# Weight chunks issued from ScalarE's queue, and the residual rows fetched earlier in the first layer

## The diff under test

The function `load_weights` and its two calls move from SyncE's program to ScalarE's, at the same places of the schedule. In the first layer ScalarE issues a chunk after the Gelu of the group. The fetches of `xr` stay on SyncE and move from groups 28 to 31 of the first layer to groups 8 to 11.

```diff
-            def load_weights(c):                       # SyncE's program
...
-                sy.wait_ge(*consumed(c - RING))
-                src = w1_s[j] if j < 8 else w2_s[j - 8]
-                sy.dma_start(out=wst[c % RING][:], in_=src.rearrange("p c e -> p (c e)")
-                             ).then_inc(d_ws[c % RING], 16)
...
-                if kind == "first" and k % 4 == 1:
-                    load_weights(16 * gs + k // 4 - 1 + RING)
-                if kind == "second" and k % 8 == 2:
-                    load_weights(16 * gs + 8 + k // 8 - 1 + RING)
...
-                if kind == "first" and k >= 28:
-                    fetch(gs, k - 28)
+                if kind == "first" and 8 <= k < 12:
+                    fetch(gs, k - 8)
...
+            def load_weights(c):                       # ScalarE's program
...
+                if w == 1:
+                    for o in (c - RING, c - 16):
+                        if o < 16:
+                            a.wait_ge(d_sc[o % RING], 16 * (o // RING + 1))
+                a.wait_ge(*consumed(c - RING))
+                src = w1_s[j] if j < 8 else w2_s[j - 8]
+                a.dma_start(out=wst[c % RING][:], in_=src.rearrange("p c e -> p (c e)")
+                             ).then_inc(d_ws[c % RING], 16)
...
                     a.activation(out=hT[:, k * 512:(k + 1) * 512], in_=bank[:, c0:c0 + 512],
                                  func=AF.Gelu, bias=b1col[:, k:k + 1]).then_inc(ac_h, 1)
+                    if k % 4 == 1:
+                        load_weights(16 * b + k // 4 - 1 + RING)
+                elif kind == "second" and k % 8 == 2:
+                    load_weights(16 * b + 8 + k // 8 - 1 + RING)
```

More of the change, by code:

```diff
@@ L585, in store_weights @@
                              ).then_inc(d_sc[c % RING], 16)
-            def load_weights(c):
[L588 to L595, removed]
-                sy.wait_ge(*consumed(c - RING))
-                src = w1_s[j] if j < 8 else w2_s[j - 8]
-                sy.dma_start(out=wst[c % RING][:], in_=src.rearrange("p c e -> p (c e)")
-                             ).then_inc(d_ws[c % RING], 16)
             def store_values(nt):
@@ L1167, in load_v @@
                             ).then_inc(d_vl[n % 2], 16)
+            def load_weights(c):
+                if not 16 <= c < 16 * NW:
+                    return
+                w, j = divmod(c, 16)
+                if w == 1:
[6 more added lines that the diff above has]
+                             ).then_inc(d_ws[c % RING], 16)
             def exp_block(m, kb, unit):
```

## The program it belongs to

```python
# x: 32 x 2048 x 1024 f32; 16 heads of 64; causal softmax
x = x + attn(layernorm(x), W_DQ, W_UQ, W_DKV, W_UKV, W_QR, W_KR, W_O, q_norm_w, k_norm_w)
h = gelu(layernorm(x) @ w1 + b1)      # w1: 1024 x 4096
x = x + h @ w2 + b2                   # w2: 4096 x 1024
```

## Baseline

| what | before |
|---|---|
| time, median of 3 runs | 4513.16 us (4508.88 to 4516.3) |
| time of the profiled execution | 4505.91 us |
| its span on the slowest core | 4504.0 us |
| TensorE (PE) busy | 3801.3 us, 84% |
| ScalarE (ACT) busy | 2007.0 us, 45% |
| VectorE (DVE) busy | 1949.7 us, 43% |
| GpSimd (POOL) busy | 1134.3 us, 25% |
| chain that ended last, by engine | PE 62%, DVE 9%, DMA 8%, ACT 8%, issue 7%, SP's queue 3% |
| bytes in SP's queue and in ACT's queue | 504.55 MB and 83.90 MB |

### Profiler output for the unedited kernel

How to read it: one execution, slowest core, us unless ns; L and a number is a source line. 1 busy time by engine, 2 the same in 40 slices (tenths; PEclk the granted TensorE clock), 3 DMA queues, 4 the chain that set the end, 5 groups by cost and what they waited for, 6 DMA issues and landing times.

```text
span 4504.0 us, 85634 instructions; the slowest of 8 cores (4479.0 to 4504.0 us)
## 1 busy us (share of the span) xinstructions
PE 3801.3 (84%) x30679; PEld 1943.7 (43%) x30679; DVE 1949.7 (43%) x2466; ACT 2007.0 (45%) x2944; POOL 1134.3 (25%) x750
## 2 busy tenths in 40 slices
PE   2467798899788988899878989899978999989978
PEld 1223444444345443444435444444444545444446
DVE  3351544635325363663325354463432446365410
ACT  2344345454343545455443544545434454544421
POOL 4341232212423232121124232231232323102010
PEclk6578999999899999999989999999989999999999
DMA  4669986565667675566477677656566766644334
GB/s 94 114 145 198 192 193 168 133 167 130 153 173 196 190 161 163 141 142 169 106 187 190 193 170 158 157 138 174 127 155 186 191 174 167 172 122 134 126 116 150
DMA packets 701279, 711.40 MB, mean 158 GB/s; under 512 B 495844, under 2 KB 610564, under 8 KB 668104
## 3 DMA queue, kind: packets, MB, share of 16 engines
q1 hardware_dynamic: 609480, 504.55, 44.0%
q0 software_dynamic: 54528, 117.46, 11.3%
q10 hardware_dynamic: 36864, 83.90, 7.0%
HBM read 504.45 MB, written 117.44 MB: 138 GB/s over the span
## 4 chain that ended last, share of the span: by engine, by line
PE 62%; DVE 9%; DMA 8%; ACT 8%; issue 7%; SPq 3%; POOL 1%; ACTq 1%; DVEq 0%; POOLq 0%
PE ps_f L928 15%; PE ps_f L901 10%; PE ps_t L901 10%; PE ps_s L780 7%; PE ps_t L807 6%; DVE mcol L1074 5%; ACT p_t L1175 4%; PE ps_pv L841 4%; PE ps_t L811 4%; PE ps_l L846 3%; DMA mrow<-mst 2%; DMA x2T<-x2h 1%; PE ps_s L865 1%; DMA xl<-x2s 1%; DVE bst L1028 1%
## 5 line engine op out<-in xcount | busy, mean ns | idle before, releaser
L1074 DVE TENSOR_REDUCE mcol<-ps_s 128x2 f32<-128x1024 f32 (+3 forms) x1280 | 1362.8, 1065 | 1192.0 <-PE ps_s L780 696.4
L1175 ACT ACTIVATE p_t<-ps_t 128x1024 bf16<-128x1024 f32 (+3 forms) x1280 | 1145.9, 895 | 1570.8 <-PE ps_t L811 823.7
L928 PE MATMUL ps_f<-wst,hT 128*128 128x256 bf16 x8192 | 1043.2, 278 | 0.0
L928 PEld LDWEIGHTS ps_f<-wst,hT 128*128 128x128 bf16 x8192 | 760.0, 99 | 284.2 <-issue 164.1
L780 PE MATMUL ps_s<-k_sb,qT 64*128 64x512 bf16 (+3 forms) x2560 | 472.1, 361 | 242.3 <-DVE mcol L1074 209.9
L807 PE MATMUL ps_t<-mrow,aux_w 64*128 64x512 bf16 (+3 forms) x2560 | 472.0, 356 | 197.2 <-DMA mrow<-mst 104.5
L901 PE MATMUL ps_f<-x2T,wst 128*128 128x512 bf16 x2048 | 487.7, 393 | 66.0 <-DMA x2T<-x2h 56.1
L1110 DVE TENSOR_REDUCE ms<-sq 128x16 f32<-128x1024 bf16 x128 | 156.1, 1220 | 894.1 <-ACT vtok L1191 894.1
L811 PE MATMUL ps_t<-qT,k_sb 64*128 64x512 bf16 (+3 forms) x2560 | 475.1, 355 | 0.0
L901 PE MATMUL ps_t<-x2T,wst 128*128 128x512 bf16 x2048 | 463.9, 379 | 12.8 <-ACT hT L1255 12.8
L841 PE MATMUL ps_pv<-p_t,v_sb 128*64 128x512 bf16 (+3 forms) x2560 | 470.0, 369 | 0.0
(11 more groups left out here) (123 smaller groups left out, 2878.4 us busy)
## 6 DMA issues: line engine op xcount, KB each, us to landing
wst<-w_s SPq DMA_DIRECT2D x240, 1024.0 KB, 6.2
xln<-x POOLq DMA_DIRECT2D x64, 512.0 KB, 5.9
xp<-x POOLq DMA_DIRECT2D x128, 256.0 KB, 5.8
x2s<-xp POOLq DMA_DIRECT2D x128, 256.0 KB, 3.6
xl<-x2s SPq DMA_DIRECT2D x64, 512.0 KB, 4.9
xr<-x2s SPq DMA_DIRECT2D x64, 512.0 KB, 8.5
y<-xr SPq DMA_DIRECT2D x64, 512.0 KB, 4.8
v_s<-vtok SPq DMA_DIRECT2D x64, 256.0 KB, 2.8
```

The source lines that it names most:

```text
L928: i = t.matmul(ps_f[:, tc * 256:(tc + 1) * 256], hT[:, kc * 512 + tc * 128:kc * 512 + (tc + 1) * 128], wst[c % RING][:, kc % 16 * 256:(kc ...
L1074: v.tensor_reduce(out=mcol[n % 2][:].rearrange("p (s c) -> p s c", c=4)[:, 2 * qt:2 * qt + 2, k], in_=ps_s[:].rearrange("p (h c) -> p h c" ...
L1175: a.activation(out=p_t[tb_n % 4][:].rearrange("p (h q) -> p h q", q=512)[:, :, q0:512], in_=ps_t[:].rearrange("p (h q) -> p h q", q=512)[: ...
```

## Measured

New time over old: 1.0129, so slower.

The kernel became slower. It took 1.0129 times as long as before, with a 95% interval of 1.0094 to 1.0164. The median of before in the same comparison was 4511.02 us, so the ratio is about 58 us. The two that remain took 4558.65 and 4584.53 us.

The account below looks back on a forecast made before the run. The prediction took TensorE to set the end, with its waits for SyncE's transposes as the time to win back. 4513 us less 48 for those waits plus 6 for ScalarE's issues gave 4471 us, between 4415 and 4532 us.

Parts of the forecast that it names:

- TensorE waits for SyncE's transposes, not for weights: TensorE hardly waits for weights; it waits for SyncE's transposing DMAs mrow, x2T and xkT, together 192.8 us.
- With the chunks on the other queue a transpose no longer shares the queue with 1 MB, and a quarter of 192.8 us comes back: SyncE's queue: transposes no longer behind 1 MB chunks taking 6.5 us to land; about 48 us of TensorE's waits saved.
- SyncE's 705.3 us of waiting for a chunk's buffer holds up some transposes: SyncE waits for a buffer in 111 of 240 loads; mostly idle running ahead, but some holds up ready transposes.
- ScalarE's issues cost 6 us: ScalarE gains 240 issues, 101 us; the 120 outside the first layer delay exponentials TensorE awaits, costing about 6 us.
- The earlier fetch counts as nothing: Fetching the residual rows earlier in the first layer was counted as no change in time.
- The way to end slower that was named: 2 MB of residual rows delay burst chunks; TensorE waits some 2 us in 15 windows, 4549 us; slower overall 0.26.

## Review

### Why the prediction was wrong

The main cause of the slower time is that a 1 MB chunk on ScalarE's queue no longer stands in line with SyncE's transposes. It runs beside them, and mrow, which TensorE needs next, lands late. TensorE's wait for mrow rose from 104.5 to 143.2 us in the slowest core. In the mean of six cores its wait for the mrow that had a chunk under way beside them rose from 17 to 46 us, while its wait for the others stayed (86 and 87 us). The rise of the wait for mrow, 30.5 us in the mean, is the largest single part of the 66.8 us that these cores lost, and not the whole. With the move of the chunks alone the kernel took 1.0103 times as long as before (1.0060 to 1.0146). With the attention's half of the chunks back on SyncE's queue it took 4510.85 us, a single run, against 4511.02 us before, and the wait for mrow in core 2 was 93.0 us.

- **"TensorE waits for SyncE's transposes, not for weights": right.** That is also where the loss came in. The prediction saw the place and got the sign wrong.
- **"With the chunks on the other queue a transpose no longer shares the queue with 1 MB, and a quarter of 192.8 us comes back": this step failed.** It took one queue as a cost to the transpose. One queue also protects it: a transpose issued just ahead of a chunk goes first. With the chunk issued right behind mrow on the same queue, mrow landed after 3.24 us and the chunk 4.2 us later. From the same place of the schedule on the other queue, an mrow whose chunk came as close landed after 6.6 us and almost together with it. In place of 48 us back, the three waits grew by 38.7 us (mrow), 3.4 us (x2T) and 2.8 us (xkT) in the slowest core. The Trainium skill, in "DMA: Bandwidth & Descriptors", section "Queues, rings and completion order", says that a DMA engine takes turns between the queues that have work for it; the trace agrees, with an mrow that was issued 0.41 us ahead of a chunk and landed 0.17 us behind it, while packets of both queues started in every microsecond from 2291 to 2301 us.
- **The same step counted waits that the chunks could not touch, and there was little to win on mrow in the rest.** Before, an mrow issued while a chunk was under way on the same queue landed after 4.31 us, and one that met no chunk after 3.82 us. What the step said of sharing a queue did hold for x2T, which landed after 5.86 us in the mean in place of 7.04. But TensorE waits only for the last x2T of a window, and none of those that it waited for had a chunk ahead of it in either kernel (cores 1 to 3). And the first of the moved chunks is issued at 591.8 us: in the 591 us ahead of it TensorE had already waited for the three transposes for 81.1 of the 192.8 us, in these rows of before:

```profile
PE ps_t L807 <- DMA mrow<-mst: 40.3, 8, 15.1
PE ps_t L877 <- DMA xkT<-xh: 28.8, 2, 25.0
PE ps_f L901 <- DMA x2T<-x2h: 12.0, 1, 12.0
```

- **How often they meet was not counted.** ScalarE and SyncE walk the same schedule, and in the changed kernel they reached the chunk and mrow at nearly the same moment: on the six cores with complete records 20.7 on average of the 128 mrow transposes had a chunk issued within 2 us behind them, 5.3 before. Those of after landed after 6.85 us, 0.9 us ahead of the chunk, and those of before after 5.6 us, 3.1 us ahead of it. So there were more meetings, and each cost more; how the loss divides between the two was not separated.
- **"SyncE's 705.3 us of waiting for a chunk's buffer holds up some transposes": wrong.** The waits went away and three other waits of SyncE grew by 716.0 us. The mean time from a transpose's input to its issue was 0.52 us before and 0.53 us after for mrow, 2.99 and 2.90 us for x2T, 2.86 and 3.08 us for xkT: the waits for a chunk had hardly held them up. A wait of a queue with nothing ready behind it is idle time.
- **"ScalarE's issues cost 6 us": right, if anything too much.** With 240 tiny stores at the same places and the same waits the kernel took 0.9983 times as long (0.9959 to 1.0007).
- **"The earlier fetch counts as nothing": right.** Alone it gave 0.9997 (0.9970 to 1.0023).
- **The way to end slower that was named, the fetch beside the burst's chunks, was not the one.** The 16 bursts grew by some 10 us together (mean of six cores), the attention before them by some 54 us.

A part of the loss is the clock: TensorE's busy time grew by 33.0 us in the slowest core for the same matmuls, at a mean granted clock of 0.931 against 0.943; in the mean of six cores it grew by 18.5 us. The clock was lower in a kernel that waits more; no run separates this part from the waits.

Not settled is whether a better order exists. Holding a chunk until mrow was used, on ScalarE's queue, brought the wait for mrow to 93.7 us but the wait for xkT to 82.3 us; issuing it right behind mrow on SyncE's queue brought them to 83.0 and 69.8 us, and x2T to 97.2 us. Both were slower than before (1.0181, with an interval of 1.0006 to 1.0356, and 1.0170, with 1.0140 to 1.0199), with the meeting moved to other transposes: to xkT in the first, to x2T in the second.

### What to carry to other kernels

Splitting large loads and small urgent transfers over two queues takes away their order: before doing it, count how often a large load is issued within a few microseconds of an urgent transfer, and which of the two goes first today. Of the waits that the change is to shorten, count only those with such a load under way. A long wait of a queue counts only if something ready stands behind it; compare the time from input ready to issue. And a change that only shifts when a load is issued must be followed to every transfer it can meet, not only to the one it was meant to spare.

### What was not expected of the hardware

After the chunk of the example was issued, the DMA engines did not share their full rate between the queues; for about 6 us they moved little. The windows of after around it (stretch, length, PE, PEld, DVE, ACT and POOL busy, clock, DMA share, GB/s; the share counts a packet's whole time where it starts, and so can be over 1):

```profile
2286.00:2292.00 6.00, 4.43 (x36) 2.90 (x36) 2.62 (x7) 1.38 (x5) 4.89 (x2) 0.72 1.86 261
2292.00:2298.00 6.00, 0.00 (x0) 0.00 (x0) 1.18 (x2) 0.00 (x0) 5.08 (x3) 0.65 0.31 60
2298.00:2304.00 6.00, 2.79 (x24) 1.50 (x26) 1.17 (x3) 1.44 (x2) 0.11 (x1) 0.50 1.07 330
```

From 2292 to 2298 us a transpose of mrow, one of x2T, a chunk and other transfers were pending, and 60 GB/s moved, against 261 and 330 GB/s around it; 16 packets of the chunk that began just before took 4.6 us each in the mean. A shorter lull stands at the same place before, when the chunk too was on SyncE's queue:

```profile
2267.00:2269.00 2.00, 0.00 (x0) 0.00 (x0) 0.00 (x0) 0.00 (x0) 1.95 (x2) 0.77 0.80 83
```

Over the six cores the packets of ScalarE's queue that took more than 1.5 us rose from 183 to 428 per core, those of SyncE's queue fell from 595 to 561. ScalarE's queue also has nearly twice as many packets after. Of the 8 KB packets on the queue that carries the chunks, 99 of 32768 took so long before and 247 of 30720 after. While a chunk and a transposing DMA were both under way, 231 GB/s moved after and 267 before (cores 1 to 3, from 650 us on). So part of mrow's delay may be not that the rate is shared but that packets stand still, which happens before too and more often after. What they wait for the trace doesn't show. The same section of "DMA: Bandwidth & Descriptors" in the Trainium skill has the engine switch queues only between packets, which alone would not explain engines that move little.
